# Moving the tail's loads into attention's last slots and setting its first four tiles four slots apart

### What is the reference?

```python
def _L1_attn_ref(x, wq, wk, wv, wo):          # 16 heads of 64; ternary weights, 8-bit activations
    q = bitlinear(x, wq).reshape(B, S, H, Dh)
    k = bitlinear(x, wk).reshape(B, S, H, Dh)
    v = bitlinear(x, wv).reshape(B, S, H, Dh)
    scores = jnp.einsum('bshd,bstd->bsht', q, k) / Dh ** 0.5   # across the heads of one token
    attn = jax.nn.softmax(scores, axis=-1)
    ctx = jnp.einsum('bsht,bstd->bshd', attn, v)
    ctx = jnp.swapaxes(ctx, 1, 2).reshape(B, S, D)
    return bitlinear(ctx, wo)

def _L1_ffn_ref(x, U1, V1, b1, U2, V2, b2):
    P = jnp.einsum('bsd,dr->bsr', x, U1)                       # 1024 -> 256
    H = jax.nn.gelu(jnp.einsum('bsr,rf->bsf', P, V1) + b1)     # 256 -> 4096
    Q = jnp.einsum('bsf,fr->bsr', H, U2)                       # 4096 -> 256
    return jnp.einsum('bsr,rd->bsd', Q, V2) + b2               # 256 -> 1024

x = x + _layernorm(_L1_attn_ref(_layernorm(x), ...))
x = x + _layernorm(_L1_ffn_ref(_layernorm(x), ...))
```

### What does the change do?

The weights of the tail (u1, v1, u2, v2) are requested by GpSimd at slot 128 of attention, after the scores of 112 groups and all projections. The biases b1 and b2 (b2 spread over 128 partitions) are requested by SyncE at slot 128, and the first four x tiles at slot 129. VectorE's wait for the biases moves from ahead of the tail to the first `add_bias`. The stages of the tail's tiles 0 to 3 stand at `d + 12 + 4n` in place of `d + 8n` in every engine's program, so tile 3 stays where it was and tiles 0, 1 and 2 come 12, 8 and 4 slots later; the measuring of tiles 4 to 7 stands 6 slots later. TensorE's two users of the transposing bank take their waits from a list of the order in which they stand.

```diff
@@ attn_sync
+        if u == NQ:
+            E.wait_ge(s.b_S, 16 * (NW - 1))
+            E.dma_start(out=m.b1[:], in_=d.b1[:]).then_inc(s.ld_const, 16)
+            E.dma_start(out=m.b2rep[:], in_=d.b2[:].broadcast_to([128, 1024])).then_inc(s.ld_const, 16)
+        if u == NQ + 1:
+            for n in range(4):
+                E.dma_start(out=m.fxs[n][:], in_=tiles(d.x2)[n]).then_inc(s.xio[n], 16)
...
+def tail_weights(E, m, s, d):
+    v1_r = d.v1.rearrange("(c p) f -> p c f", p=128)
+    u2_r = d.u2.rearrange("(c p) n -> p c n", p=128)
+    E.wait_ge(s.b_S, 16 * (NW - 1))
+    E.wait_ge(s.b_pp, 24 * NW)
+    E.dma_start(out=m.u1[:], in_=d.u1.rearrange("(c p) n -> p c n", p=128)).then_inc(s.ld_low, 16)
+    for j in range(2):
+        E.dma_start(out=m.v1[:, :, 2048 * j:2048 * (j + 1)],
+                    in_=v1_r[:, :, 2048 * j:2048 * (j + 1)]).then_inc(s.ld_up, 16)
+        E.dma_start(out=m.u2[:, 16 * j:16 * (j + 1), :],
+                    in_=u2_r[:, 16 * j:16 * (j + 1), :]).then_inc(s.ld_rank, 16)
+    E.dma_start(out=m.v2[:], in_=d.v2.rearrange("(c p) f -> p c f", p=128)).then_inc(s.ld_rank, 16)
...
@@ attn_gpsimd
+        if u == NQ:
+            tail_weights(E, m, s, d)
...
+def step(g, d):
+
+    for n in range(4):
+        if g == d + 12 + 4 * n:
+            return n
+    n = due(g, d)
+    return n if n is not None and n >= 4 else None
...
+def wait_turned(E, s, kind, n):
+    at = TURNED.index((kind, n)) - 1
+    if at >= 0:
+        kind, n = TURNED[at]
+        if kind == "flip":
+            E.wait_ge(s.o_take, n + 1)
+        else:
+            E.wait_ge(s.x_take, NT + n + 1)
...
@@ measured
-        if 32 * (n // 4 - 1) - 43 + 5 * (n % 4) == g:
+        if 32 * (n // 4 - 1) - 43 + 5 * (n % 4) + (6 if n < 8 else 0) == g:
...
@@ tail_sync
-    for n in range(4):
-        fetch_x(n)
-    E.dma_start(out=m.b1[:], in_=d.b1[:]).then_inc(s.ld_const, 16)
-    E.dma_start(out=m.b2rep[:], in_=d.b2[:].broadcast_to([128, 1024])).then_inc(s.ld_const, 16)
...
@@ tail_scalar, and the same for every stage of the other engines
-        n = due(g, FIRST + 15)
+        n = step(g, FIRST + 15)
...
@@ tail_vector, add_bias
+        if n == 0:
+            E.wait_ge(s.ld_const, 112)
...
@@ tail_vector
-    E.wait_ge(s.ld_const, 112)
...
@@ tail_tensor
-        if n >= 2:
-            E.wait_ge(s.x_take, NT + n - 1)
-        elif n:
-            E.wait_ge(s.o_take, n)
+        wait_turned(E, s, "flip", n)
...
-        if n + 1 < NT:
-            E.wait_ge(s.o_take, n + 2)
-        else:
-            E.wait_ge(s.x_take, NT + n)
+        wait_turned(E, s, "turn", n)
...
@@ tail_gpsimd
-    E.wait_ge(s.o_max, 4)
-    E.dma_start(out=m.u1[:], in_=d.u1.rearrange("(c p) n -> p c n", p=128)).then_inc(s.ld_low, 16)
-    for j in range(2):
-        E.dma_start(out=m.v1[:, :, 2048 * j:2048 * (j + 1)],
-                    in_=v1_r[:, :, 2048 * j:2048 * (j + 1)]).then_inc(s.ld_up, 16)
-        E.dma_start(out=m.u2[:, 16 * j:16 * (j + 1), :],
-                    in_=u2_r[:, 16 * j:16 * (j + 1), :]).then_inc(s.ld_rank, 16)
-    E.dma_start(out=m.v2[:], in_=d.v2.rearrange("(c p) f -> p c f", p=128)).then_inc(s.ld_rank, 16)
```

More of the change, by code:

```diff
@@ L2010, in attn_tensor, with attn_gpsimd @@
                 attn_turn(E, m, s, 4 * (k + 1) + i - 11)
-def attn_gpsimd(E, m, s, own):
+def tail_weights(E, m, s, d):
[10 more added lines that the diff above has]
+    E.dma_start(out=m.v2[:], in_=d.v2.rearrange("(c p) f -> p c f", p=128)).then_inc(s.ld_rank, 16)
+def attn_gpsimd(E, m, s, d, own):
     for u in USLOTS:
         k, i = u // 16, u % 16
+        if u == NQ:
+            tail_weights(E, m, s, d)
         if k + 1 < NW:
@@ L2069, in due, with turned_uses @@
     return n if rest == 0 and 0 <= n < NT else None
+def step(g, d):
[4 more added lines that the diff above has]
+    return n if n is not None and n >= 4 else None
+def turned_uses():
+    uses = []
+    for g in TSLOTS:
+        for kind, d in (("turn", FIRST + 16), ("flip", FIRST + 3)):
+            n = step(g, d)
+            if n is not None:
+                uses.append((kind, n))
+    return uses
+TURNED = turned_uses()
+def wait_turned(E, s, kind, n):
[6 more added lines that the diff above has]
+            E.wait_ge(s.x_take, NT + n + 1)
 def measured(g):
     for n in range(4, NT):
-        if 32 * (n // 4 - 1) - 43 + 5 * (n % 4) == g:
+        if 32 * (n // 4 - 1) - 43 + 5 * (n % 4) + (6 if n < 8 else 0) == g:
             return n
@@ L2141, in tail_sync @@
             E.dma_start(out=y_t[n], in_=m.fxs[n % XT][:]).then_inc(s.xio[n % XT], 16)
-        n = due(g, FIRST + 20)
+        n = step(g, FIRST + 20)
         if n is not None and n + 4 < NT:
@@ L2205, in tail_scalar @@
             rescale(n)
-        n = due(g, FIRST + 15)
+        n = step(g, FIRST + 15)
         if n is not None:
             norm(n)
-        n = due(g, FIRST + 10)
+        n = step(g, FIRST + 10)
         if n is not None:
             leave(n)
-        n = due(g, FIRST)
+        n = step(g, FIRST)
         if n is not None:
@@ L2287, in tail_vector @@
             add_bias(n)
-        n = due(g, FIRST + 17)
+        n = step(g, FIRST + 17)
         if n is not None:
             accept(n)
-        n = due(g, FIRST + 13)
+        n = step(g, FIRST + 13)
         if n is not None:
@@ L2294, in tail_vector @@
         for half in (1, 0):
-            n = due(g, FIRST + 7 + half)
+            n = step(g, FIRST + 7 + half)
             if n is not None:
                 close(n, half)
-        n = due(g, FIRST + 4)
+        n = step(g, FIRST + 4)
         if n is not None:
@@ L2407, in tail_tensor @@
             outer(n)
-        n = due(g, FIRST + 16)
+        n = step(g, FIRST + 16)
         if n is not None:
@@ L2411, in tail_tensor @@
         for half in (1, 0):
-            n = due(g, FIRST + 6 + half)
+            n = step(g, FIRST + 6 + half)
             if n is not None:
                 multiply(n, half)
-        n = due(g, FIRST + 3)
+        n = step(g, FIRST + 3)
         if n is not None:
@@ L2424, in tail_gpsimd @@
 def tail_gpsimd(E, m, s, d, own):
-    v1_r = d.v1.rearrange("(c p) f -> p c f", p=128)
-    u2_r = d.u2.rearrange("(c p) n -> p c n", p=128)
     def close(n):
@@ L2481, in tail_gpsimd @@
             finish(n)
-        n = due(g, FIRST + 13)
+        n = step(g, FIRST + 13)
         if n is not None:
             small(n)
-        n = due(g, FIRST + 11)
+        n = step(g, FIRST + 11)
         if n is not None:
             residual(n)
-        n = due(g, FIRST + 8)
+        n = step(g, FIRST + 8)
         if n is not None:
@@ L2531, in gpsimd_program @@
     ffn_gpsimd(E, m, s, own)
-    attn_gpsimd(E, m, s, own)
+    attn_gpsimd(E, m, s, d, own)
     tail_gpsimd(E, m, s, d, own)
```

### Where does the old version spend its time?

One profiled execution on the slowest core, in us unless ns is written; L12 is line 12 of the kernel. 1 busy time (PEld: TensorE's weight loads), 2 busy tenths in 40 slices (PEclk: granted clock), 3 DMA queues, 4 the chain that ended last, 5 costly groups with the idle time before them and its releaser, 6 DMA issues.

```text
span 2399.8 us, 36113 instructions; the slowest of 8 cores (2372.7 to 2399.8 us)
## 1 busy us (share of the span) xinstructions
PE 2033.9 (85%) x10718; PEld 944.8 (39%) x10718; DVE 1796.5 (75%) x3086; ACT 1587.4 (66%) x2462; POOL 1100.3 (46%) x1437
## 2 busy tenths in 40 slices
PE   3898666699999999999998699999982689998995
PEld 1344223244444444444443244444442244444442
DVE  5779858999999999999886668888864445555543
ACT  3777477765656565656895547777774377777664
POOL 4678710355656555555547511211101435555544
PEclk8999878899999999999999899999995899999997
DMA  9798796320303030302457468989798721222111
GB/s 278 238 308 284 238 297 187 103 72 34 106 27 97 34 90 33 91 36 88 158 183 246 165 132 138 159 147 155 116 183 180 158 81 69 99 104 97 71 45 79
DMA packets 254919, 324.55 MB, mean 135 GB/s; under 512 B 176734, under 2 KB 182878, under 8 KB 254732
## 3 DMA queue, kind: packets, MB, share of 16 engines
q1 hardware_dynamic: 244136, 301.78, 46.3%
q10 hardware_dynamic: 4612, 15.22, 1.6%
q0 software_dynamic: 5984, 5.24, 1.5%
HBM read 227.29 MB, written 75.50 MB: 126 GB/s over the span
## 4 chain that ended last, share of the span: by engine, by line
PE 41%; DVE 26%; issue 9%; ACT 7%; POOL 7%; DMA 7%; SPq 2%; ACTq 0%; POOLq 0%; DVEq 0%
PE c_psH L1399 10%; PE c_psO L1434 9%; PE b_psP L1952 5%; PE f_psO L2342 3%; DVE c_cv L1274 2%; PE f_psH L2361 2%; PE f_psQ L2374 2%; DVE c_mnb L1288 2%; DVE c_w L497 2%; PE b_psP L1960 2%; DVE c_mxb L1287 2%; PE f_psO L2391 1%; DVE c_cv L1276 1%; PE a_psY L851 1%; PE f_psH L2351 1%
## 5 line engine op out<-in xcount | busy, mean ns | idle before, releaser
L1399 PE MATMUL c_psH<-c_xqT,c_w 128*128 128x512 bf16 x2048 | 505.0, 392 | 75.0 <-DVE c_cv L1276 74.1
L1399 PEld LDWEIGHTS c_psH<-c_xqT,c_w 128*128 128x128 fp8e4 x2048 | 199.9, 100 | 336.9 <-issue 125.4
L1181 ACT ACTIVATE c_cv<-c_psH,c_cw 128x512 f32<-128x512 f32 x256 | 175.0, 684 | 199.1 <-PE c_psH L1399 198.6
L1434 PE MATMUL c_psO<-c_w,c_h2b 128*128 128x512 fp8e4 x1024 | 243.7, 384 | 11.5 <-DVE c_h2b L1310 9.6
L1858 ACT ACTIVATE b_pr<-b_psS,b_nb,b_scl 128x128 bf16<-128x128 f32 x512 | 192.4, 463 | 85.3 <-DVE b_nb L1899 74.7
L1434 PE MATMUL c_psO<-c_w,c_h2a 128*128 128x512 fp8e4 x1024 | 243.7, 382 | 1.9 <-DVE c_h2a L1310 1.9
L1274 DVE SCALAR_TENSOR_TENSOR c_cv<-c_psH,c_cw,c_cv 128x510 f32<-128x510 f32 x256 | 189.3, 739 | 70.4 <-ACT c_cv L1181 69.3
L1952 PE MATMUL b_psP<-b_xqT,c_w 128*128 128x512 bf16 x1024 | 233.2, 381 | 3.9 <-ACT b_vtok L1847 2.6
L2180 ACT ACTIVATE f_hs<-f_psH,f_b 128x512 bf16<-128x512 f32 x256 | 167.1, 688 | 90.4 <-PE f_psH L2361 89.6
L1276 DVE SCALAR_TENSOR_TENSOR c_cv<-c_psH,c_cw,c_cv 128x510 f32<-128x510 f32 x256 | 191.6, 748 | 9.1
L1200 ACT ACTIVATE c_ur<-c_uf,cmagic 128x512 f16<-128x512 f32 x256 | 179.3, 711 | 22.8 <-DVE c_h2b L1310 9.1
(11 more groups left out here) (311 smaller groups left out, 4247.2 us busy)
## 6 DMA issues: line engine op xcount, KB each, us to landing
c_h2b<-c_w2t SPq DMA_DIRECT2D x58, 512.0 KB, 5.8
c_xs<-x SPq DMA_DIRECT2D x52, 512.0 KB, 4.7
c_xr<-x SPq DMA_DIRECT2D x32, 512.0 KB, 3.4
x<-c_xr SPq DMA_DIRECT2D x32, 512.0 KB, 2.6
c_h2a<-x SPq DMA_DIRECT2D x8, 2048.0 KB, 10.0
b_ctx<-b_cx SPq DMA_DIRECT2D x32, 512.0 KB, 4.2
c_h2a<-b_ctx SPq DMA_DIRECT2D x32, 512.0 KB, 5.6
a_xs<-x SPq DMA_DIRECT2D x24, 512.0 KB, 8.2
```

Of the source, the lines that this page charges most:

```text
L1181: E.activation(m.cv[i % 4][:], m.psH[i % 2][:], AF.Identity, scale=m.cw[:, 1, i:i + 1])._wait_ge(s.c_up, g + 1).then_inc(s.c_mid, 1)
L1399: ins = E.matmul(h[:], m.w1[:, c, 128 * i:128 * (i + 1)], m.cxqT[k % 2][:, c, :], start=(c == 0), stop=(c == 7))
L1434: ins = E.matmul(o[:, 512 * half:512 * (half + 1)], m.h2[k % 2][:, c, 128 * t:128 * (t + 1)], m.w2[:, c, 512 * half:512 * (half + 1)], sta ...
```

### How long did it take before?

| what | value |
| --- | --- |
| time, median of 3 (lowest, highest) | 2410.22 us (2407.43, 2492.13) |
| the profiled execution: time, span of its slowest core (core 1) | 2401.43 us, 2399.8 us |
| spans of the 8 cores | 2372.7 to 2399.8 us |
| busy share of the span: TensorE, VectorE, ScalarE, GpSimd | 85%, 75%, 66%, 46% |
| 1780 to 1818 us: TensorE busy, granted clock, DMA share | 22.56 of 38 us, 0.78, 0.88 |
| 1818 to 1858 us: the same | 8.66 of 40 us, 0.50, 0.82 |
| 1858 to 1890 us: the same | 20.04 of 32 us, 0.76, 1.13 |
| 1890 to 1930 us: the same | 22.78 of 40 us, 0.85, 0.36 |
| 1930 to 1990 us: the same | 56.98 of 60 us, 0.99, 0.20 |
| SyncE issues four transposes from | 1810.29, 1817.46 and 1824.48 us |
| `flip` of the first tail tile on TensorE | 1843.19 us |

### What was expected?

The prediction saw no engine full at the hand-over, the chain running through transfers, then single tiles' stages. Terms -13.4 - 9 + 11 = -11.4, taken as -13, from near 2409 gave 2396 us, range 2381 to 2412.

### What happened to the run time?

Run time went up by 0.57%.

The changed kernel takes 2419.78 us (median of 5; lowest 2416.68) beside 2407.55 us for the kernel before (median of 5; lowest 2404.03): ratio 1.0057, 95% interval 1.0037 to 1.0076, or 13.7 us more by the ratio. The profiled execution took 2421.18 us, with a span of 2419.6 us on core 7.

The account below looks back on a forecast made before the run.

Parts of the forecast that it names:

- VectorE's wait for b2: Hand-over from attention to tail: without the wait the first multiply starts near 1845.2, not 1858.58; 13.4 us saved, all on path.
- the spacing: Tail's first four tiles, four slots apart: 7.5 us per tile instead of about 10, with the last tile 9 us less.
- the last tile: End of the tail's ramp, tile 3 to the first `low`: 1 to 2 us saved.
- were in time before and stay so: Tail from `low` on: nothing changes, since the weights arrive in time before and after the change.
- the price of the loads in attention: Attention's softmax transposes: about 9 us per round of four, 2 more, over four and a half rounds; attention ends 11 us later.
- some transfers would find gaps: DMA queues in attention's last stretch: some moved transfers fit free time, so the sum of -11.4 is taken as -13 us.
- the issue: SyncE at attention's end: 2 us for its extra issues and a slower last store.
- an even share of the engines: Attention's DMA: most of the moved 36.7 us adds to attention, 35 more against 22.4 saved, 2422 us; no own chance given.

### Why was the prediction wrong?

It forecast 2396 us, 13 below the kernel before; measured were 2419.8 us, a ratio of 1.0057, 13.7 us above.

**The main cause.** The early requests hold up attention's DMA transposes. From the tail's first request of context tiles to its first quantise the kernel before needs 91.7 us (median of the cores) and the changed kernel 129.6: 38 us more, against some 22 us that the rest of the change saves behind it. The weights alone do most of it: with the weights early and x and biases late that stretch took 118.4 us, 27 more, and the kernel was slower by a ratio of 1.0041 in spite of all that the change saves. With all requests back behind attention it took 91.8 us, as before, and the kernel was 13.7 us faster than the kernel before.

**Right: VectorE's wait for b2.** The prediction had the first multiply start 13.4 us sooner behind the context once VectorE no longer waits for b2 ahead of the tail. It starts 3.4 us behind it, not 16.9: 13.5 us. With this wait moved and nothing else the kernel before took 12.0 us less (ratio 0.9950), so nearly all of it was on the path.

**Right in size, with a condition unsaid: the spacing.** The prediction gave 9 us to tiles four slots apart. The first `low` follows the first multiply after 43.5 us in place of 53.9, 10.4 us less: the first and fourth multiply start 11.2 us closer together, where 7.6 had been expected, and the last tile gave back 0.8 where 1 to 2 were to be saved, so the sum came out nearer than its parts. With the change's loads in place but tiles eight slots apart the ratio to the kernel before was 1.0104, some 11 us above the change. The prediction's remark that the weights "were in time before and stay so" held for the changed kernel, but it left unsaid that the gain hangs on it: with the weights requested late, `hidden` waited 13.2 us for v2 on the slowest core, and four-slot spacing then bought only 1.7 us over the moved wait alone, which is within the noise.

**Wrong: the price of the loads in attention.** This is the step that failed, by its size. The prediction took 9 us for each round of four transposes, 2 more than before, 11 us in all with SyncE's issues, and then took 2 off since some transfers would find gaps. It was 38. The estimate rested on two landings of the kernel before, 6.55 us in ordinary company and 11.16 us behind the fetch of eight context tiles. Those tiles are 4.2 MB, but each of them landed within 11.3 us of its request; the 5.24 MB of weights take 36.7 us of all 16 engines, so the company lasts through several rounds. In 12 us from 3 us after their first request the weights' queue had 96.8% of the engines' time and moved 1.65 MB, while SyncE's queue, with the transposes, moved 0.41 MB, where it had moved 1.60 in 12 us of the kernel before. A transpose then landed after as much as 19.8 us (6.5 at most before in that stretch). And there were few gaps to find: in the kernel before SyncE's queue had 81.0, 99.7, 76.0 and 67.3% of the engines' time in the four stretches of 12 us from 1794 us on.

The delay follows the bytes. With biases and x late, half of the weights early (2.62 MB) cost attention 13.9 us, all of them (5.24 MB) 26.7. The weights' queue had 36.7 us of the sixteen engines' time, so about seven tenths of it came on top of attention. That is what an account by free engine time gives, as an estimate: the four shares leave about 9 of 48 us free, and 36.7 less 9 is 28. These rows were there before the change, and a DMA share of 0.82 to 0.88 averaged over 40 us said much the same. By the Trainium skill, "DMA: Bandwidth & Descriptors", section "Issuing engines are not separate DMA queues", transfers started by different engines run on the same 16 DMA engines and interleave; the traces agree, with the weights' queue at 96.8% and SyncE's at 20.4% side by side.

**Missed: the issue.** The prediction put 2 us on SyncE's extra issues and a slower last store. The last store of a context tile took 3.88 us as before (3.86), but with the weights in flight the issue of b1 (16 KB) took 8.97 us and of four x tiles 10.63 us, all in front of transposes in the same program; in the kernel with biases and x early and the weights late they took 2.05 and 3.61. Biases and x early cost attention 6.4 us by themselves and 11.2 on top of the weights (129.6 less 118.4; 7.7 in the kernel with tiles eight slots apart, 126.1 less 118.4). A single transpose took SyncE up to 16.51 us to issue while half of the weights moved.

**The sum as measured**, from the medians over the cores: 37.9 in attention less 22.1 in the ramp (68.3 to 46.2) gives 15.8 us, beside 13.7 measured. The prediction had named this side, an even share of the engines with 35 us on top of attention and a time of 2422 us, and left it outside its range. That its 2422 lies so near the measured 2419.8 is in part luck: the shares were not even, the weights alone brought 27 us and not 35, and the other 11 came with x and the biases, which that case had left out.

What stays open is how the engines divide their time between the two queues packet by packet; the traces show the shares and not the rule. Whether smaller pieces of the weights, spread over the slots, would have been cheaper was not tried.

### What carries over to other kernels?

Before a load is moved forward into a stretch, read that stretch's DMA share and the queue table of a few microseconds of it: where the landing of small transfers (here transposes) sets the pace and the engines are near full, take as the price the engine time of the load less what the stretch leaves free, and not a small slowdown per transfer. Here 36.7 less 9 us came near the 26.7 measured. Ask separately what waits for the load where it was: here the worth lay in one wait that stood too early, and moving that wait alone gave 12.0 us with no transfer moved. A shorter pipeline start is worth only what the next operand's arrival allows (11 us with the weights there, 1.7 with them late), so price the two together.

### What did the runs show of the hardware that was not expected?

- Issuing can stall as long as moving. With another queue's bulk load in flight, one DMA transpose took SyncE 16.51 us to issue (median 1.18 us in the kernel before), and a 16 KB load 8.97 us (2.05 us without the bulk load).
- The share was uneven: in 12 us from 3 us after the request the bulk queue had 96.8% of the engines' time and the queue of transposes 20.4%; in the kernel before the latter had 67.3 to 99.7% in four such windows.
- The bytes counted and not the start of the load: 13.9 us for 2.62 MB and 26.7 us for 5.24 MB, about 5 us per MB in both. Whether two loads cost more than their sum is not shown: 26.7 us for the weights and 6.4 for x and biases alone stand beside 37.9 and 34.4 us for both, in two kernels with the same requests.
